# ScalarE's deviation and normalisation of the next group, placed behind the copy of the third tile instead of the second

## The chip, the cores and the metric

The kernel runs on one core of a Trainium2 chip. The metric is the device time of one execution in microseconds (us), lower is better. Engines are TensorE (PE in the profile, its weight loads PEld), VectorE (DVE), ScalarE (ACT), GpSimd (POOL) and SyncE (SP). Each takes its own instructions in the order in which they are written; semaphores order the engines against each other.

## The reference, cut to what matters

Two transformer layers on x of 2 x 2048 x 256 in fp32, each an attention and a feed-forward part behind modulated layer norms. The change is in the part that joins them: the residual of layer 0's experts, layer 1's first norm, and the projection to queries, keys (with rotary embedding) and values.

```python
x = x + gb * _L0_ffn_ref(h, ...)                 # experts: two rows of weights and outputs per token
h = _layernorm(x, axis=-1) * (1 + ca) + sa       # layer 1
qkv = (h @ Wqkv).reshape(b, l, 3, H, DH)
q = q * cos + rotate_half(q) * sin
k = k * cos + rotate_half(k) * sin
```

## The kernel before

The program is a row of stages, one `nc.Block` each, which follow each other. `stage_project` is the one that the change touches. It treats 4096 tokens as 32 tiles of 128, in NG = 8 groups of G = 4 tiles (groups 0 to 7 and tiles 0 to 3 below). The loops are unrolled, and the order on each engine is the order of the code; nothing else schedules it.

The work of a group g, by engine and line:

- GpSimd gathers the two expert outputs per token (`gather`, L1161), two groups ahead, and scales the mixed update (`update`, L1170).
- ScalarE and VectorE mix the two outputs into `c_mix` (`mix_first` L1283, `mix_second` L1194), for group g + 2, near the end of group g.
- VectorE adds the update to x and takes the statistics of the next group (`residual`, L1207, L1210, L1213). ScalarE takes the square root (`deviation`, L1287), VectorE the inverse and the shift (`inverse`, L1217, L1219), and ScalarE normalises four tiles (`normalise`, L1295, 4 instructions of 128x256). TensorE transposes them (L1372, 8 instructions), and ScalarE brings them to SBUF with the modulation applied (`turned`, L1302).
- Per tile, `project(g, s)` on TensorE multiplies by the weights: queries and keys (L1384, 4 matmuls) into `qk_ps`, values (L1389, 4 matmuls) into `v_ps`. Each of these is a single PSUM buffer. ScalarE copies them out (`copies(g, s)`: `queries_keys` L1311, `values` L1315). VectorE applies the rotary embedding (`rotate(g, s)`, L1226, L1227, L1228, L1232), and TensorE turns the result to channels first (`turn_channels`, L1379, 4 transposes).
- At the end of the group ScalarE rounds the turned tiles to their high parts (`high`, L1325; in groups 2 and 6 also `c_kept`, L1329), and VectorE makes the remainders (`remainders`, L1246). SyncE writes them to DRAM (L1146).

Waits that matter here: `project(g, s)` of tile 1, 2 and 3 waits on `qk_read`, which ScalarE raises when it has copied tile s - 1 out of `qk_ps`. Tile 1's also waits on `low_ready`, the remainders of the group before. VectorE's order inside group g is: rotate tile 1, residual and inverse of group g + 1, rotate tiles 2 and 3, mixing of group g + 2, remainders, rotate tile 0 of group g + 1. `turned` waits on the transposes of the next group, and `high` on the last `turn_channels`.

Of the kernel before, what the change touches and what calls it, by code (L numbers as in the profile page):

```python
# [1086 lines left out]
def stage_project(k):  # L1087
    nc, io = k.nc, k.io
    with ExitStack() as ctx:
# [40 lines left out]
        with nc.Block() as block:  # L1130
            @block.sync
            def _(sp):
                sp.dma_start(gb0[:], k.modrow_dram[0][:, GBI, :].partition_broadcast(P)).then_inc(w_in, 16)
                sp.dma_start(k.mods[:].rearrange("p b m d -> p (b m d)"),
                             k.modrow_dram[1].rearrange("b m d -> (b m d)").partition_broadcast(P)).then_inc(w_in, 16)
                sp.dma_start(wqkv[:], io["L1_Wqkv"].rearrange("(c p) n -> p c n", p=P)).then_inc(w_in, 16)
                sp.dma_start(rope[:].rearrange("p a t d -> p (a t) d"), io["rope"].rearrange("a (t p) d -> p (a t) d", p=P)).then_inc(w_in, 16)

                for a, m in enumerate((SA, CA)):
                    for b in range(B):  # L1140
                        sp.dma_start(modT[:, a, b, :], k.modrow_dram[1][b, m, :].rearrange("(c p) -> p c", p=P), allow_slow_non_contiguous=True).then_inc(w_in, 16)
                sp.nop().then_inc(parts_out, 16 * 2 * DC)
                for g in range(NG):
                    for c in range(2 * DC):
                        sp.wait_ge(low_ready, g * 2 * DC + c + 1)
                        sp.dma_start(k.qk_dram[c, :, :, bass.ts(g, GT)].rearrange("a p n -> p a n"), parts[:, c].bitcast(F32)).then_inc(parts_out, 16)  # L1146
                    if g % GB == 3:
                        for c in range(DC):
                            sp.wait_ge(dlow_ready, g // GB + 1)
                            sp.dma_start(k.kd_dram[c, :, :, bass.ts(g // GB, GT)].rearrange("a p n -> p a n"),  # L1150
                                         dparts[:, c].bitcast(F32)).then_inc(dparts_out, 16)
                sp.wait_ge(parts_out, 16 * 2 * DC * (NG + 1))
                sp.wait_ge(dparts_out, 16 * DC * B)
# [121 lines left out]
            @block.scalar  # L1275
            def _(act):
                def mix_first(i, u):

                    g = i * 2 + u
                    act.wait_ge(y_in[u], 16 * 2 * G * (i + 1))  # L1280
                    act.wait_ge(mix_used, g + 1)
                    for s in range(G):
                        nc.scalar.activation(mix[:, s, :], Y[:, u, s, 0, :], ACT.Copy, scale=k.wts[:, 0, bass.ds(g * G + s, 1)]).then_inc(first_ready, 1)  # L1283

                def deviation(g):
                    act.wait_ge(stats_ready, (g + 1) * G)
                    nc.scalar.activation(std[:], mv[:, :, 1], ACT.Sqrt, bias=k.eps[:, 0:1]).then_inc(std_ready, 1)  # L1287

                def normalise(g):

                    act.wait_ge(minus_ready, g + 1)

                    act.wait_ge(hT_done, g + 1)
                    for s in range(G):
                        nc.scalar.activation(xn[:, s, :], k.x[:, bass.ds(g * G + s, 1), :].rearrange("p o d -> p (o d)"), ACT.Identity,  # L1295
                                             bias=minus[:, s:s + 1], scale=std[:, s:s + 1]).then_inc(xn_ready, 1)

                def turned(g):

                    act.wait_ge(hT_done, g + 2)  # L1300
                    for c in range(DC):
                        nc.scalar.activation(hT[:, c, :], hT_ps[:, c, :], ACT.Identity, bias=modT[:, 0, g // GB, c:c + 1],  # L1302
                                             scale=modT[:, 1, g // GB, c:c + 1]).then_inc(hT_ready, 1)

                def queries_keys(g, s):

                    t = g * G + s
                    act.wait_ge(qk_done, t + 1)
                    if t >= 2:
                        act.wait_ge(rot_ready, t - 1)  # L1310
                    nc.scalar.copy(qk[:, s % 2].rearrange("p h d -> p (h d)"), qk_ps[:]).then_inc(qk_read, 1)  # L1311

                def values(g, s):
                    act.wait_ge(v_done, g * G + s + 1)
                    nc.scalar.copy(k.v[:, bass.ds(g * G + s, 1), :, :].rearrange("p t h d -> p (t h d)"), v_ps[:, 0:D]).then_inc(v_read, 1)  # L1315

                def high(g):

                    act.wait_ge(T_done, (g + 1) * G)
                    act.wait_ge(parts_out, 16 * 2 * DC * (g + 1))  # L1320
                    for c in range(2 * DC):
                        if g % GB == 3 and c == DC:

                            act.wait_ge(more_ready, g // GB + 1)
                        nc.scalar.activation(parts[:, c, 0, :], T_ps[:, c, :], ACT.Copy, scale=0.25 if c < DC else 1.0).then_inc(hi_ready, 1)  # L1325
                        if g % GB == 2 and c >= DC:
                            if g >= GB:
                                act.wait_ge(more_ready, g // GB)
                            nc.scalar.copy(kept[:, c - DC, :], T_ps[:, c, :]).then_inc(kept_ready, 1)  # L1329
                    if g % GB == 3:  # L1330
                        if g >= GB:
                            act.wait_ge(dparts_out, 16 * DC * (g // GB))
                        nc.scalar.copy(dparts[:, :, 0, :], more[:]).then_inc(hi_ready, 1)

                def copies(g, s):
                    queries_keys(g, s)
                    values(g, s)

                act.wait_ge(w_in, 128)
                mix_first(0, 0)  # L1340
                deviation(0)
                normalise(0)
                mix_first(0, 1)
                turned(0)
                copies(0, 0)
                for g in range(NG):
                    ahead = g + 1 < NG
                    copies(g, 1)
                    if ahead:
                        deviation(g + 1)  # L1350
                        normalise(g + 1)
                    copies(g, 2)
                    copies(g, 3)
                    if g + 2 < NG:
                        mix_first((g + 2) // 2, g % 2)
                    if ahead:
                        turned(g + 1)
                    high(g)
                    if ahead:
                        copies(g + 1, 0)  # L1360
# [954 lines left out]
```

## Time and profile before

| | us |
|---|---|
| median of 3 runs | 2735.09 (2734.47 to 2736.35) |
| profiled execution | 2739.56 |
| its span | 2737.7 |
| TensorE busy in the span | 2324.2 (85%) |
| VectorE busy | 1888.4 (69%) |
| ScalarE busy | 1560.1 (57%) |
| GpSimd busy | 484.4 (18%) |

The profile is one execution. Each engine's busy time is a sum over all stages; the projection stage with its groups lies between 795 and 990 us of the span. The rows on which the prediction rests stand in a section below.

### The profile page before, as it was taken

What the parts mean: (1) busy time and instruction counts of PE and PEld (TensorE: products, weight loads), DVE (VectorE), ACT (ScalarE), POOL (GpSimd) and SP (SyncE); (2) the same over time, 40 slices, a digit from 0 to 9 for tenths busy, and PEclk for the clock granted to TensorE, in tenths of its full rate; (3) what the DMA queues carried; (4) which work ended last, traced back from release to release, by engine and by line L of the source; (5) the groups of instructions that cost most, each with busy time, mean ns of one, the idle gap of its engine ahead of it and who ended that gap; (6) DMA issues with size and microseconds to landing.
All of it is one profiled execution on the core that took longest, in us unless ns stands there. A gap on an engine that the chain in (4) does not pass through costs nothing. (4 is left out here: it accounts for less than half of the span.)

```text
span 2737.7 us, 35743 instructions
## 1 busy us (share of the span) xinstructions
PE 2324.2 (85%) x12274; PEld 1206.8 (44%) x12274; DVE 1888.4 (69%) x4438; ACT 1560.1 (57%) x2086; POOL 484.4 (18%) x475
## 2 busy tenths in 40 slices
PE   5968799999947747999999999999999999678886
PEld 2667756666624423333333333333333333245554
DVE  3557623333336748888888888888888886389896
ACT  2324111111124424888888888888888888555552
POOL 0023211111154210000000000000000000177775
PEclk8965589999978866999999999999999999899998
DMA  7633111111144361313323332332332330177776
GB/s 233 214 88 99 56 39 46 45 45 47 46 116 137 125 133 27 57 36 61 62 45 48 61 54 39 61 57 36 61 61 39 54 61 25 63 221 224 248 225 178
DMA packets 127228, 244.46 MB, mean 89 GB/s; under 512 B 29991, under 2 KB 70439, under 8 KB 120651
## 3 DMA queue, kind: packets, MB, share of 16 engines
q1 hardware_dynamic: 89770, 147.78, 24.2%
q0 software_dynamic: 27056, 85.09, 10.6%
q10 hardware_dynamic: 10224, 9.31, 1.0%
q8 instruction: 101, 1.65, 0.3%
q14 instruction: 77, 0.62, 0.1%
HBM read 187.67 MB, written 53.37 MB: 88 GB/s over the span
## 5 line engine op out<-in xcount | busy, mean ns | idle before, releaser
L1620 DVE TENSOR_REDUCE t_peak<-t_mx_ps 128x2 f32<-128x1024 f32 (+1 forms) x896 | 936.6, 1069 | 198.7 <-PE t_mx_ps L1717 188.4
L1680 ACT ACTIVATE t_p<-t_sT_ps 128x1024 f32<-128x1024 f32 x1024 | 991.5, 1022 | 128.9 <-PE t_sT_ps L1742 128.8
L1717 PE MATMUL t_mx_ps<-t_k,t_q 48*128 48x512 f32 x1792 | 503.9, 442 | 87.4 <-DVE t_peak L1620 87.4
L1753 PE MATMUL t_pv_ps<-t_p,t_v 128*32 128x512 f32 x4096 | 546.4, 605 | 0.7 <-ACT t_p L1680 0.6
L1742 PE MATMUL t_sT_ps<-t_q,t_k 50*128 50x512 f32 x2048 | 485.3, 440 | 15.2 <-DMA t_q<-t_negT 11.0
L1742 PEld LDWEIGHTS t_sT_ps<-t_q,t_k 50*128 50x128 f32 x2048 | 205.2, 185 | 351.9 <-ACT t_p L1680 281.4
L1717 PEld LDWEIGHTS t_mx_ps<-t_k,t_q 48*128 48x128 f32 x1792 | 221.0, 190 | 303.7 <-DVE t_peak L1620 233.6
L1917 POOL DMA_INDIRECT p_Y<-in_L_table_dram,p_sl x256 | 258.2, 1009 | 225.6 <-DVE p_sl L2002 149.1
L1591 POOL COPY t_v<-v 128x256 f32<-128x256 f32 x32 | 12.7, 400 | 1213.6 <-PE t_pv_ps L1753 1213.6
L1055 DVE TENSOR_TENSOR e_fuse<-e_u_ps,e_silu 128x512 f32<-128x512 f32 x71 | 49.1, 692 | 204.1 <-PE e_u_ps L989 204.1
L1688 ACT ACTIVATE t_gain<-t_sT_ps 128x1024 f32<-128x1024 f32 x128 | 131.1, 1024 | 102.0 <-PE t_sT_ps L1717 102.0
L1616 DVE CUSTOM_DVE_ANT_0 t_sums<-t_mx_ps,t_gain 128x512 f32<-128x512 f32 x256 | 174.3, 681 | 0.0
L1753 PEld LDWEIGHTS t_pv_ps<-t_p,t_v 128*32 128x32 f32 x4096 | 80.6, 108 | 182.3 <-issue 180.8
L2182 PE MATMUL p_out_ps<-p_Y,p_diag 128*128 128x256 f32 x512 | 124.3, 398 | 33.5 <-ACT p_diag L2109 33.2
L1033 ACT COPY e_y<-e_y_ps 128x256 f32<-128x256 f32 x71 | 26.4, 373 | 202.4 <-PE e_y_ps L998 202.4
L989 PE MATMUL e_g_ps<-wg,e_xT 128*128 x284 | 135.6, 600 | 0.6 <-issue 0.6
L998 PE MATMUL e_y_ps<-wd,e_fuseT 128*128 x568 | 134.3, 379 | 0.9 <-DVE e_fuseT L1059 0.9
L989 PE MATMUL e_u_ps<-wu,e_xT 128*128 x284 | 134.2, 595 | 0.0
L958 POOL DMA_INDIRECT e_x<-h_dram,e_sl x73 | 69.1, 947 | 353.7 <-DVE e_sl L1063 350.7
L2182 PEld LDWEIGHTS p_out_ps<-p_Y,p_diag 128*128 128x128 f32 x512 | 100.5, 199 | 67.0 <-ACT p_diag L2109 46.7
L1027 ACT ACTIVATE e_silu<-e_g_ps 128x512 f32<-128x512 f32 x71 | 42.4, 597 | 152.4 <-PE e_g_ps L989 152.4
L2172 PE MATMUL p_sim_ps<-wsim,p_hT 128*128 128x512 f32 x256 | 120.0, 614 | 10.8 <-ACT p_hT L2093 10.8
(227 smaller groups left out, 2729.1 us busy)
## 6 DMA issues: line engine op xcount, KB each, us to landing
t_q<-qk_dram SPq DMA_DIRECT2D x192, 128.0 KB, 4.9
t_k<-qk_dram SPq DMA_DIRECT2D x192, 128.0 KB, 7.8
qk_dram<-c_parts SPq DMA_DIRECT2D x32, 512.0 KB, 4.1
ys_dram<-e_y ACTq DMA_DIRECT2D x71, 128.0 KB, 1.7
od_dram<-t_o SPq DMA_DIRECT2D x128, 64.0 KB
od<-od_dram SPq DMA_DIRECT2D x16, 512.0 KB, 5.7
t_kd<-kd_dram SPq DMA_DIRECT2D x192, 32.0 KB, 7.9
x_res<-in_L_attn_x_dram SPq DMA_DIRECT2D x1, 4096.0 KB, 20.7
```

Of the source, the lines that this page charges most:

```text
L989: mm = nc.tensor.matmul(ps[:], XT[:, w, c, :], weight[:, bass.ds(e, 1), c, :], start=(c == 0), stop=(c == DC - 1))
L998: mm = nc.tensor.matmul(y_ps[:, 0:D], fuseT[:, c, :], k.wd[:, bass.ds(e, 1), c, :], start=(c == 0), stop=(c == FC - 1))
L1616: nc.vector.tensor_tensor_reduce(sums[:], mx_ps[:, 2, :], gain[:, jm % 2, GAINING.index(tile), :], 1.0, LOWEST, ALU.add, ALU.max, peak[:, ...
L1620: nc.vector.reduce_max(peak[:, w, at:at + count], mx_ps[:, 0:2, :] if count == 2 else mx_ps[:, 2:3, :], AX.X).then_inc(mx_read, 1)
L1680: nc.scalar.activation(probs[:, kt % 2, hf * 1024:(hf + 1) * 1024].rearrange("p (j n) -> p j n", n=512), sT_ps[:, slot], ACT.Exp).then_inc ...
L1688: nc.scalar.activation(gain[:, jm % 2], sT_ps[:, slot], ACT.Relu).then_inc(e_done, 1)
L1717: return nc.tensor.matmul(to, q[half:half + ROWS, u, m * P:(m + 1) * P], keys[half:half + ROWS, u], start=True, stop=True)
L1742: mm = nc.tensor.matmul(sT_ps[:, slot, j, :], kk[half:half + ROWS + PARTS, u, kt * P:(kt + 1) * P], q[half:half + ROWS + PARTS, u, qb * 51 ...
L1753: mm = nc.tensor.matmul(pv_ps[j * VW:(j + 1) * VW, :], v[:, u, kt, :], probs[:, kt % 2, j * 512:(j + 1) * 512], start=(kt == 0), stop=(kt ...
L1917: nc.gpsimd.indirect_dma_start(Y[:, u, j, :], None, io["L1_table"], bass.IndirectOffsetOnAxis(ap=sl[:, u, j:j + 1], axis=0)).then_inc(y_in ...
L2172: mm = nc.tensor.matmul(sim_ps[:, u % 2, n * 512:(n + 1) * 512], hT[:, c, u * P:(u + 1) * P], k.wsim[:, c, n * 512:(n + 1) * 512], start=( ...
L2182: mm = nc.tensor.matmul(out_ps[:, 0:D], diag[:, v % 2, j, :], Y[:, v, j, D:], start=(j == 0), stop=(j == PH - 1))
```

## The change

Inside ScalarE's loop over the groups, `copies(g, 2)` stands ahead of `deviation(g + 1)` and `normalise(g + 1)` instead of behind them. That is all:

```diff
                 for g in range(NG):
                     ahead = g + 1 < NG
                     copies(g, 1)
+                    copies(g, 2)
                     if ahead:
                         deviation(g + 1)
                         normalise(g + 1)
-                    copies(g, 2)
                     copies(g, 3)
                     if g + 2 < NG:
                         mix_first((g + 2) // 2, g % 2)
```

ScalarE's order in group 0, as a difference between before (-) and the change (+). `c_qk` and `v` are the two copies of a tile, `c_std` the deviation, `c_xn` the normalisation; the name behind "waits" is the semaphore (`c_st` statistics, `c_minus` the shift, `c_rot` a rotated tile):

```order
 L1311 COPY c_qk<-c_qk_ps 128x512 [waits c_qk]
 L1315 COPY v<-c_v_ps 128x256 [waits c_v]
+L1311 COPY c_qk<-c_qk_ps 128x512 [waits c_rot,c_qk]
+L1315 COPY v<-c_v_ps 128x256 [waits c_v]
 L1287 ACTIVATE c_std<-c_mv,eps 128x4 [waits c_st]
 L1295 ACTIVATE c_xn<-x_res,c_minus,c_std 128x256 [waits c_hT,c_minus]
 L1295 ACTIVATE c_xn<-x_res,c_minus,c_std 128x256 x3
-L1311 COPY c_qk<-c_qk_ps 128x512 [waits c_rot,c_qk]
-L1315 COPY v<-c_v_ps 128x256 [waits c_v]
 L1311 COPY c_qk<-c_qk_ps 128x512 [waits c_rot,c_qk]
 L1315 COPY v<-c_v_ps 128x256 [waits c_v]
```

The copies of tile 2 have moved from behind the normalisation of the next group to ahead of its deviation; those of tile 3 have stayed behind it. The same piece stands in groups 0 to 6; group 7 has no next group and is as it was.

TensorE's order is the same in both. This is its piece in group 0 from the products of tile 2 on (`c_qkr` is raised by the copy of queries and keys, `c_vr` by that of the values):

```order
L1384 MATMUL c_qk_ps<-c_wqkv,c_hT 128x512 [waits c_qkr]
L1384 MATMUL c_qk_ps<-c_wqkv,c_hT 128x512
L1389 MATMUL c_v_ps<-c_wqkv,c_hT 128x256 [waits c_vr]
L1389 MATMUL c_v_ps<-c_wqkv,c_hT 128x256
L1379 MATMUL c_T_ps<-ident,c_rot 128x128 [waits c_rot]
L1379 MATMUL c_T_ps<-ident,c_rot 128x128 x3
L1384 MATMUL c_qk_ps<-c_wqkv,c_hT 128x512 [waits c_qkr]
L1384 MATMUL c_qk_ps<-c_wqkv,c_hT 128x512
L1389 MATMUL c_v_ps<-c_wqkv,c_hT 128x256 [waits c_vr]
L1389 MATMUL c_v_ps<-c_wqkv,c_hT 128x256
L1379 MATMUL c_T_ps<-ident,c_rot 128x128 [waits c_rot]
```

Nothing moved here: the second pair of L1384 is tile 3, which waits for the copy of tile 2, and the last row is the turning of tile 2, which waits for its rotation.

## Rows read from the trace of the kernel before

**Rows 1.** Windows, group 1: length, then busy us of each engine, clock, DMA share, GB/s.
```profile
core 0: us, PE busy (x) PEld busy (x) DVE busy (x) ACT busy (x) POOL busy (x), PEclk, DMA share, GB/s
830.94:854.19 23.25, 16.75 (x57) 10.12 (x57) 15.74 (x37) 10.87 (x24) 10.95 (x9) 0.85 0.41 135
```

**Rows 2.** Waits of the stage: who waited for whom, us in total, times, longest.
```profile
PE c_qk_ps L1384 <- ACT c_qk L1311: 36.3, 8, 5.0
```

**Rows 3.** Timeline of group 1: start us, us, engine, line, operation [idle before <- releaser].
```profile
838.86 1.03 PE L1389 MATMUL c_v_ps<-c_wqkv,c_hT 128*128 128x256 f32 x4
839.72 0.60 PE L1379 MATMUL c_T_ps<-ident,c_rot 128*128 128x128 f32 x4
...
841.96 0.30 ACT L1287 ACTIVATE c_std<-c_mv,eps 128x4 f32<-128x4 f32 x1 [4.69 <-DVE c_mv L1213]
842.70 2.07 ACT L1295 ACTIVATE c_xn<-x_res,c_minus,c_std 128x256 f32<-128x256 f32 x4 [0.44 <-DVE c_minus L1219]
844.68 0.56 ACT L1311 COPY c_qk<-c_qk_ps 128x512 f32<-128x512 f32 x1
845.15 0.36 ACT L1315 COPY v<-c_v_ps 128x256 f32<-128x256 f32 x1
845.28 0.69 DVE L1226 TENSOR_TENSOR c_t<-c_qk,c_rope 128x512 f32<-128x512 f32 x1 [2.61 <-ACT c_qk L1311]
845.30 3.78 PE L1384 MATMUL c_qk_ps<-c_wqkv,c_hT 128*128 128x512 f32 x4 [4.98 <-ACT c_qk L1311]
846.67 0.69 DVE L1232 TENSOR_TENSOR c_rot<-c_t 128x512 f32<-128x512 f32 x1
848.87 1.91 PE L1389 MATMUL c_v_ps<-c_wqkv,c_hT 128*128 128x256 f32 x4
849.12 0.59 ACT L1311 COPY c_qk<-c_qk_ps 128x512 f32<-128x512 f32 x1 [3.60 <-PE c_qk_ps L1384]
851.09 1.71 ACT L1283 ACTIVATE c_mix<-c_y,wts 128x256 f32<-128x256 f32 x4
851.43 1.04 PE L1372 MATMUL c_hT_ps<-ident,c_xn 128*128 128x128 f32 x8
852.70 1.43 ACT L1302 ACTIVATE c_hT<-c_hT_ps,c_modT 128x512 f32<-128x512 f32 x2
852.91 1.67 DVE L1194 SCALAR_TENSOR_TENSOR c_mix<-c_y,wts,c_mix 128x256 f32<-128x256 f32 x4 [1.02 <-ACT c_mix L1283]
854.03 2.05 ACT L1325 ACTIVATE c_parts<-c_T_ps 128x512 fp32r<-128x512 f32 x4
854.19 1.98 PE L1384 MATMUL c_qk_ps<-c_wqkv,c_hT 128*128 128x512 f32 x4 [1.29 <-ACT c_hT L1302]
854.73 2.48 DVE L1246 SCALAR_TENSOR_TENSOR c_parts<-c_T_ps,c_parts 128x512 fp32r<-128x512 f32 x4
```

**Rows 4.** Timeline, the same moments in groups 2 and 6.
```profile
867.94 0.56 ACT L1311 COPY c_qk<-c_qk_ps 128x512 f32<-128x512 f32 x1
875.16 1.67 DVE L1194 SCALAR_TENSOR_TENSOR c_mix<-c_y,wts,c_mix 128x256 f32<-128x256 f32 x4 [0.17 <-ACT c_mix L1283]
...
960.85 0.56 ACT L1311 COPY c_qk<-c_qk_ps 128x512 f32<-128x512 f32 x1
969.96 1.57 ACT L1325 ACTIVATE c_parts<-c_T_ps 128x512 fp32r<-128x512 f32 x3
```

**Rows 5.** TensorE's clock: four windows, columns as in rows 1, and a timeline row.
```profile
827.54:830.94 3.40, 1.82 (x17) 1.54 (x16) 2.36 (x7) 3.36 (x8) 0.00 (x0) 1.00 0.00 0
844.50:845.00 0.50, 0.00 (x0) 0.00 (x0) 0.00 (x0) 0.50 (x2) 0.14 (x1) 0.58 0.20 74
912.50:913.00 0.50, 0.00 (x0) 0.00 (x0) 0.33 (x2) 0.10 (x1) 0.21 (x1) 0.85 1.27 352
1015.00:1065.00 50.00, 30.95 (x76) 12.70 (x76) 40.81 (x55) 5.38 (x5) 0.00 (x0) 0.50 0.25 34
...
910.17 0.60 PE L1379 MATMUL c_T_ps<-ident,c_rot 128*128 128x128 f32 x4
```

**Rows 6.** DMA issues of the stage: median us from issue to landing.
```profile
c_y<-ys_dram,c_sl POOLq DMA_INDIRECT x48, 3.0
```

## The prediction

> **What bounds the kernel now.** I looked first at the stage that the diff touches and asked what holds its period. The kernel runs on one core, and its stages follow each other, so time saved in the projection stage is saved at the end. The window over one group of four tiles shows the stage's shape: 23.25 us, in which TensorE, the busiest engine, has 16.75 us of work [rows 1]. So the period is set by a chain of waits, not by an engine. The list of waits names it: TensorE waits 36.3 us in all for ScalarE's copy of queries and keys, in 8 pieces, the longest 5.0 us [rows 2]. Seven of them are alike, one in each group that has a next one.
>
> The timeline of group 1 (groups counted from 0) shows where a piece comes from [rows 3]. TensorE ends tile 2's value product and the turning of tile 1 at about 840.3. It cannot start tile 3, since `project(g, 3)` waits until tile 2 has been copied out of the one PSUM buffer. Tile 2's result is there at about 839.1 (the copies start 0.25 us after the value product begins, as at 848.87 and 849.12). But ScalarE stands in front of that copy in the deviation of group 2, whose statistics come only at 841.9, then in the normalisation (842.70, 2.07 us). The copy starts at 844.68, and TensorE restarts at 845.30. I call this moment, the first copy behind the normalisation, the **mark**. The pause costs a second time: the clock has fallen meanwhile (the half microsecond from 844.50 has 0.58 [rows 5]), so tile 3 takes 3.78 and 1.91 us where 1.98 and 1.03 are the warm times [rows 3]. ScalarE gets tile 3 only at 849.12. From the mark to VectorE's mixing of the next-but-one group (852.91) it is 8.23 us, to TensorE's next group (854.19) 9.51 us.
>
> **The change, part by part.** Nothing is added or removed. In seven groups ScalarE's two copies of tile 2 move ahead of the deviation and four normalisations. The orders of TensorE, VectorE, GpSimd and SyncE stay; the moved step issues no transfer and passes no queue but ScalarE's own.
>
> *Tile 2's copies, now ahead.* The first starts at 839.1 and ends at 839.7, the second follows the value product (ends 839.89) and is done by about 840.3. The statistics are ready at 841.9, so ScalarE is free 1.6 us before the deviation may begin: the deviation is not delayed and the mark stays at 844.68. This slack is the cover of the moved work; if it were gone, each microsecond beyond it would delay the mark by as much.
>
> *TensorE's tile 3.* It starts behind the turning of tile 1, at about 840.2, warm, and is done at about 843.0, 1.7 us before the mark. The 5.0 us pause and the 3.57 us to the value product both go from the path.
>
> *VectorE.* Its order is unchanged, but tile 2 is there when it comes out of the inverse. Rotation of tile 2 runs from 842.7 and takes 2.08 us (845.28 to 847.36 in the rows of before), to 844.8. Tile 3 is copied at the mark, so its rotation starts where tile 2's did, 845.28, and ends at 847.36. The mixing can start at 847.4. Its input, ScalarE's first mixing, starts right behind the value copy (845.15 + 0.36 = 845.5) and ends at 847.2, which is just in time. So the mixing moves from 852.91 to 847.4: **5.5 us earlier**.
>
> *TensorE and ScalarE behind it.* The turning of tile 2 waits for the rotation (844.8), the eight transposes of group 2 follow at 845.3 and end at 846.3. ScalarE comes to them at 847.1, so they don't hold it (before: 852.70, 5.6 later). The turning of tile 3 follows its rotation: 847.4 to 848.1, ahead of the high parts, which start at 848.4. The remainders on VectorE then start at 849.2, with the first high part done at 849.0. Both engines are moved by about the same amount; VectorE by a little less, and since TensorE's tile 1 of the next group waits for its remainders, 5.5 us is what I take. What is late next is VectorE's own line: inverse, rotation, the copy of tile 3, rotation, mixing, remainders.
>
> *The seven groups.* Group 1 stands for 0, 1 and 5, which have the same work and the same cold tile: 3 x 5.5 = 16.5. Group 2 came back to the warm clock earlier: 7.22 us from mark to mixing against 8.23 [rows 4], so 1.0 less: 4.5. Groups 3 and 4 I put halfway between, at 5.0 each, 10.0; this is an estimate. Group 6 has no mixing: its high parts start 9.11 us behind the mark [rows 4]; after the change they wait for the turning of tile 3, which ends 3.4 us behind it: 5.7. **Sum: 16.5 + 4.5 + 10.0 + 5.7 = 36.7 us.** Were all groups like the least or the best, it would be 7 x 4.5 = 31.5 or 7 x 5.7 = 39.9.
>
> The profiled execution took 2739.56 us; less 36.7 that is 2702.9. It lies 4.5 above the median of the runs, 2735.09, and on that scale the forecast is **2698.4 us**.
>
> *Cover on the queues.* The period falls from 23.3 to about 17.7 us. GpSimd's share of a group is 10.95 us [rows 1], so it still fits; its gathers land 3.0 us after their issue [rows 6] and are used by the mixing more than a period later. Nothing else waits for what moved.
>
> **The clock is the uncertain term.** Between tile 3's value product (done 843.0) and the next group's projection (848.5) TensorE would do only transposes: 16 of them, with pauses of 1.9 and 1.1 us. What do the rows say? In the trace TensorE once had 3.40 us with nothing but 16 transposes and short pauses, 1.82 us busy, and the clock stayed at 1.00, the 2.4 GHz level [rows 5]. In group 4 it stopped at 910.77, and the half microsecond from 912.50 already has 0.85: the clock fell 2.1 us after the stop [rows 5]. My stretch, 5.5 us with transposes in its middle, lies between the two. I take the clock as staying up, since it resembles the first row more: the engine works, rests and works again, and is not left alone for 5 us as in group 4.
> The Trainium skill speaks against it: TensorE: Matmul & The Clock Gate, Part 4 (PE-mode transpose), says that transposes don't count as activity for the clock gate as matmuls do. By that rule the whole 5.5 us would be rest, and the clock would be down in most groups, which is the first rival; by the row of the 16 transposes it would not.
>
> **The rivals.**
> 1. *The clock falls during the transposes.* Then the next group's tile 0 runs at 1.2 GHz: 3.78 + 1.91 against 1.98 + 1.03 is 2.7 us more. Warm, it would be done at 851.4, and the remainders, for which tile 1 waits too, at 851.7; so 0.3 is hidden and 2.4 us are lost. In all seven groups that is 16.8: 2698.4 + 16.8 = **2715.2**. If it also slows the transposes themselves, some more. For it: the 2.1 us of group 4. Against it: the 3.40 us row.
> 2. *A wait takes the place of the one removed, in part:* TensorE reaches tile 2 late (cold), its copies overrun the slack of 1.6 us and push the deviation. One cold tile is 2.7 us late, 1.1 beyond the slack, 7.7 us in seven groups: **2706**. It needs a cold TensorE in the middle of a group, where it is busy without a break; it would come on top of rival 1.
> 3. *The stage is slower.* TensorE never gets back to 2.4 GHz, because its work is now broken by waits at every tile. In attention's first part it was busy 30.95 of 50 us and stayed at 0.50 [rows 5]. All cold, a group needs 4 x 5.5 us for the tiles (3.78 + 1.91 less the overlap of 0.2) and about 5.5 for the 24 transposes (twice four times 0.60 and 1.04, less what overlaps), 27.5 us against 23.25: 4.2 more, seven times 29: **2764**. It decides from the point where no tile triple runs warm. Against it: tiles 0 to 2 follow each other without a long pause and restore the clock in every group of before.
> 4. *The change does nothing:* the copies do not come early, because tile 2 itself is late. The order of rows shows that they do move, and 839.1 is far ahead of 844.68. **2735**.
>
> **How the numbers follow.** Forecast 2698.4 has 0.70, with its own range 2695 to 2704 from the two ends of the sum. Rival 1 has 0.18 (in some or all groups, 2701 to 2718), rival 2 has 0.06, rival 3 has 0.03, rival 4 has 0.03. The range goes from 2694 to 2716, which takes in the forecast's ends and rival 1 in all groups at its plain price. A difference of 0.2% is 5.5 us, about what a measurement of this kernel can tell from no change: faster 0.94, same 0.03, slower 0.03.
>
> **What the changed profile would show.** TensorE's waits for the copy of queries and keys fall from 36.3 us in 8 pieces to about 1.5 in one. VectorE no longer waits for tile 2 behind the inverse. ScalarE's copy behind the normalisation is tile 3's, and its mixing follows 0.7 us behind the mark. The group takes 17.7 us instead of 23.25, with clock near 1.00 instead of 0.85. The waits of the channel turning for the rotation grow by about 3 us a group (1.9 and 1.1) and cost nothing. If the first product of a group takes 3.78 us, rival 1 holds; if the deviation starts right behind a copy with no idle time before it, rival 2. I am wrong if the mark moves against the end of the statistics, or if the mixing waits for Y or for the transposes of the next group.

## The result, and the profile after

| | median, us | runs |
|---|---|---|
| before | 2735.72 (2734.47 to 2736.62) | 4 |
| change | 2700.22 (2697.03 to 2701.20) | 4 |

The ratio is 0.9864 with a 95% interval of 0.9851 to 0.9877: 37 us faster (33.6 to 40.8); the two medians alone differ by 35.5. The forecast was 2698.4 in a range of 2694 to 2716. The profiled execution after took 2700.87 us, its span is 2699.1.

The windows over whole groups, from one group's first product to the next one's, columns as in [rows 1]. First the change, all groups (group 7 to its last remainder):

```profile
core 0: us, PE busy (x) PEld busy (x) DVE busy (x) ACT busy (x) POOL busy (x), PEclk, DMA share, GB/s
805.25:824.71 19.46, 15.97 (x56) 9.57 (x56) 13.66 (x32) 8.98 (x20) 9.41 (x9) 0.88 0.22 63
824.71:842.50 17.79, 13.92 (x56) 8.41 (x57) 15.63 (x37) 10.86 (x24) 11.03 (x9) 1.00 0.52 177
842.50:860.30 17.80, 13.92 (x56) 8.41 (x57) 15.63 (x37) 10.88 (x24) 11.05 (x9) 1.00 0.53 177
860.30:878.47 18.17, 13.92 (x56) 8.41 (x56) 15.81 (x37) 11.62 (x26) 10.18 (x9) 1.00 0.52 174
878.47:897.80 19.33, 14.11 (x57) 8.33 (x57) 17.90 (x39) 11.72 (x25) 11.21 (x9) 1.00 0.62 217
897.80:915.37 17.57, 13.91 (x56) 8.40 (x56) 15.45 (x36) 10.85 (x24) 2.37 (x1) 1.00 0.33 121
915.37:932.43 17.06, 13.76 (x57) 8.48 (x57) 14.42 (x33) 9.32 (x19) 2.36 (x1) 1.00 0.33 123
932.43:952.83 20.40, 12.72 (x50) 7.51 (x48) 15.54 (x26) 9.79 (x19) 0.00 (x0) 0.93 0.38 141
...
790.90:952.83 161.93, 114.20 (x448) 69.09 (x448) 132.26 (x292) 92.44 (x191) 66.81 (x55) 0.93 0.42 143
```

The same view of before, its last groups and the stage as a whole:

```profile
947.11:970.11 23.00, 16.69 (x56) 10.06 (x56) 14.36 (x33) 9.37 (x20) 2.36 (x1) 0.85 0.24 91
970.11:990.14 20.03, 12.83 (x48) 7.62 (x48) 15.54 (x26) 9.61 (x19) 0.00 (x0) 0.95 0.39 144
...
791.66:990.14 198.48, 130.98 (x448) 77.78 (x448) 133.08 (x292) 92.30 (x191) 66.45 (x55) 0.84 0.34 117
```

The last line of each is the projection stage, from the first mixing to VectorE's last remainder: 198.48 against 161.93, **36.55 us less**. I call the length of this window the *stage length* below. Group 1 went from 23.25 [rows 1] to 17.79, the clock in it from 0.85 to 1.00. TensorE's busy time fell by 2.8 us in that group with the same matmuls: it is the cold tile that is gone. VectorE's is the same. It is now the busiest engine, 15.63 of 17.79 us.

The timeline of group 1 after the change, the moments of [rows 3]:

```profile
833.05 0.59 ACT L1311 COPY c_qk<-c_qk_ps 128x512 f32<-128x512 f32 x1 [1.78 <-PE c_qk_ps L1384]
833.91 0.37 ACT L1315 COPY v<-c_v_ps 128x256 f32<-128x256 f32 x1 [0.28 <-PE c_v_ps L1389]
834.15 1.88 PE L1384 MATMUL c_qk_ps<-c_wqkv,c_hT 128*128 128x512 f32 x4
835.96 0.30 ACT L1287 ACTIVATE c_std<-c_mv,eps 128x4 f32<-128x4 f32 x1 [1.67 <-DVE c_mv L1213]
836.58 0.68 DVE L1226 TENSOR_TENSOR c_t<-c_qk,c_rope 128x512 f32<-128x512 f32 x1
838.68 0.56 ACT L1311 COPY c_qk<-c_qk_ps 128x512 f32<-128x512 f32 x1
838.72 0.65 PE L1379 MATMUL c_T_ps<-ident,c_rot 128*128 128x128 f32 x4 [1.82 <-DVE c_rot L1232]
839.34 0.69 DVE L1226 TENSOR_TENSOR c_t<-c_qk,c_rope 128x512 f32<-128x512 f32 x1 [0.68 <-ACT c_qk L1311]
839.41 1.71 ACT L1283 ACTIVATE c_mix<-c_y,wts 128x256 f32<-128x256 f32 x4
841.47 1.68 DVE L1194 SCALAR_TENSOR_TENSOR c_mix<-c_y,wts,c_mix 128x256 f32<-128x256 f32 x4
842.50 1.98 PE L1384 MATMUL c_qk_ps<-c_wqkv,c_hT 128*128 128x512 f32 x4 [0.36 <-ACT c_hT L1302]
```

Tile 2 is copied at 833.05, right behind its product, and TensorE starts tile 3 at 834.15 without a pause and warm. ScalarE then idles 1.67 us for the statistics. The mark is at 838.68, now tile 3's copy. The mixing starts 2.79 us behind it (8.23 before, 2.7 forecast), the next group 3.82 (9.51 before). The waits of the stage answer to [rows 2]:

```profile
PE c_T_ps L1379 <- DVE c_rot L1232: 23.0, 15, 1.9
PE c_qk_ps L1384 <- ACT c_qk L1311: 1.8, 1, 1.8
```

TensorE's wait for ScalarE's copy went from 36.3 us to 1.8. Its waits for rotated tiles are now 23.0 us (3.1 before) and cost nothing, since VectorE sets the period.

### The profile page after: what moved, and what is told of

Its sections match the earlier page's. It is cut to its first block and busy times, and to the rows that moved or that the text cites. A ratio compares the mean times of both kernels' runs of the same rounds, so it can differ in the third digit from the quotient of the medians.

```text
span 2699.1 us, 35743 instructions
## 1 busy us (share of the span) xinstructions
PE 2311.5 (86%) x12274; PEld 1199.8 (44%) x12274; DVE 1887.7 (70%) x4438; ACT 1561.0 (58%) x2086; POOL 486.0 (18%) x475
```

## The experiments

The runs after the whole program differ by more than the stage does: the change was run and profiled again (change_again) beside warm_matmuls_5, fill12 and late_low, with a span of 2704.0 against 2699.1 and a stage length of 161.49 against 161.93. So I read each kernel's stage length in its profile beside its median.

### How much of the gain is the clock?

Three kernels keep before's order and its pause, and fill the pause with useless work for TensorE: ten matmuls (warm_matmuls), five (warm_matmuls_5) or forty transposes (warm_transposes). The diffs are against before.

```diff
                     for s in range(1, G):
+                        if s == 3 and ahead:
+                            for n in range(10):      # warm_matmuls_5: range(5)
+                                nc.tensor.matmul(hT_ps[:, n % 2, :], wqkv[:, 0, 0:P], wqkv[:, 1, 0:512], start=True, stop=True)
                         pe.wait_ge(qk_read, g * G + s)
```
```diff
+                        if s == 3 and ahead:
+                            for n in range(40):
+                                nc.tensor.transpose(hT_ps[:, n % 2, 0:P], k.ident[:], k.ident[:])
```

> The kernel before with its old order, but ten extra matmuls of 512 columns (results never used, written to the idle PSUM tile c_hT_ps) fill TensorE's pause before tile 3 in groups 0 to 6. The pause stays, only the clock is kept up. Theory: the 5.5 us of a group are about half pause and half cold clock. With tile 3 warm its two copies come 1.8 and 2.7 us earlier, the mixing behind the mark at about 5.6 us instead of 8.2; sum over the groups 3 x 2.7 + 1.7 + 2.2 + 2.0 + 2.9 = about 17 us, 2718 us. Rival: only the pause matters, the clock adds nothing to the chain, 2735 us. Other rival: the matmuls themselves delay tile 3, slower than before.

> As warm_matmuls, but the pause is filled with forty extra transposes of 128x128 (results never used). Theory, from the row of before in which 16 transposes with short pauses left the clock at 1.00: transposes hold the clock as matmuls do, tile 3 is warm, about 17 us faster than before, 2718 us, the granted clock 1.00 through the groups. Rival, the rule of the Trainium skill (TensorE: Matmul & The Clock Gate, Part 4) that transposes don't count as matmuls do: the clock falls as in the kernel before, tile 3 takes 3.78 us, 2735 us.

> As warm_matmuls with five extra matmul calls; each was found to be two instructions of 0.43 us, so ten calls filled 8.6 us and overran the pause of 5.0; five fill 4.3 us. Theory: as warm_transposes, 16 to 17 us less than before in the projection stage, 2719 us, tile 3 warm. Rival: the extra work on TensorE is itself what made warm_matmuls slow, no gain, 2736 us.

| kernel | median, us | ratio to before (95%) |
|---|---|---|
| warm_matmuls | 2744.53 | 1.0027 (1.0014 to 1.0041) |
| warm_transposes | 2722.00 | 0.9934 (0.9909 to 0.9959) |
| warm_matmuls_5 | 2713.73 | 0.9917 (0.9897 to 0.9936) |

The stage windows of warm_matmuls, warm_transposes and warm_matmuls_5, in this order:

```profile
789.05:994.31 205.26, 172.82 (x588) 96.15 (x588) 133.07 (x292) 92.34 (x191) 66.44 (x56) 0.95 0.33 113
```
```profile
790.66:972.62 181.96, 145.33 (x728) 100.41 (x728) 133.07 (x292) 92.37 (x191) 66.55 (x55) 0.94 0.37 127
...
836.63:841.77 5.14, 4.53 (x43) 4.29 (x41) 2.10 (x11) 2.89 (x7) 3.57 (x4) 1.00 0.37 104
...
841.77 1.98 PE L1384 MATMUL c_qk_ps<-c_wqkv,c_hT 128*128 128x512 f32 x4 [0.61 <-ACT c_qk L1311]
```
```profile
789.62:971.27 181.65, 144.59 (x518) 82.26 (x518) 133.05 (x292) 92.24 (x191) 66.28 (x55) 0.94 0.37 127
```

warm_matmuls missed, by my sizing: each call is two instructions (140 more than before in the stage for 70 calls), so the filler took 8.6 us, more than the pause, and delayed tile 3. With half of it, and with transposes, the stage is 16.8 and 16.5 us shorter than before, as expected (17). So **about 16.5 of the 36.6 us are the clock, and about 20 the pause itself.**

The transposes settle the point on which my first rival hung. The window from 836.63 to 841.77 holds only the end of before's own transposes and the forty extra ones, and the clock is 1.00 throughout; tile 3 behind it takes 1.98 us. Forty transposes without a pause between them hold the 2.4 GHz level here. The Trainium skill (TensorE: Matmul & The Clock Gate, Part 4, PE-mode transpose) says that they don't count as activity as matmuls do; in this case the measurement decides against it. It does not speak for a stretch with rests in it, like the one in the change; fill7 and fill12 below do.

### Do the groups add up?

The changed order in the odd groups alone; the diff is against the change.

```diff
                     copies(g, 1)
-                    copies(g, 2)
+                    if g % 2:
+                        copies(g, 2)
                     if ahead:
                         deviation(g + 1)
                         normalise(g + 1)
+                    if g % 2 == 0:
+                        copies(g, 2)
                     copies(g, 3)
```

> The changed order in groups 1, 3 and 5 alone, the old one in 0, 2, 4 and 6. Theory: each group saves its own share and hands nothing on, 5.5 + 5.2 + 5.6 = 16 us, 2719 us; in the profile the changed groups take 17.6 to 18.3 us and the others 22 to 25. Rival: the gain depends on the clock of the neighbouring groups, so a changed group between old ones saves clearly less (3 us or under), 2726 us or more.

2719.51 us, ratio 0.9933 (0.9907 to 0.9958). Two groups and the stage:

```profile
829.36:846.93 17.57, 13.92 (x56) 8.42 (x57) 15.42 (x37) 10.87 (x24) 11.05 (x9) 1.00 0.53 179
846.93:870.38 23.45, 16.46 (x56) 9.74 (x56) 15.95 (x38) 10.84 (x24) 10.92 (x9) 0.85 0.40 135
...
790.16:972.25 182.09, 123.22 (x448) 73.55 (x448) 132.67 (x292) 92.21 (x191) 66.26 (x55) 0.87 0.37 127
```

198.48 less 182.09 is 16.4 us for three groups (16 expected). Group 1, between two old ones, takes 17.57, and groups 3 and 5 take 18.12 and 17.57: each changed group saves its own share. The groups left in the old order are less steady. Group 2 takes 23.45 against 22.25 in before, since the clock came back later in it (0.85 for the group against 0.92), and group 6 takes 22.24 against 23.00. Over the four old groups these differences come to 0.2 us.

### How wide is the cover of the moved copies, and what does a falling clock cost?

Extra copies of 128x256 on ScalarE (n = 3, 7 or 12, results unused) stand between tile 2's copies and the deviation of the changed kernel (the diff leaves out the line that declares `fill`):

```diff
                     copies(g, 2)
                     if ahead:
+                        for n in range(7):
+                            nc.scalar.copy(fill[:, n, :], wqkv[:, 0, 0:D])
                         deviation(g + 1)
```

> The changed kernel with three extra copies of 128x256 on ScalarE (results unused), about 0.43 us each, 1.3 us in all, between tile 2's copies and the deviation, in groups 0 to 6. Theory: they lie in the 1.67 us in which ScalarE waits for the statistics, so the time stays at that of the changed kernel, 2700 us (within 1.5). Rival: ScalarE's line is the bound, 7 x 1.3 = 9 us more, 2709 us.

> As fill3 with seven extra copies, about 3.0 us. Theory: 1.67 us are hidden and 1.3 us push the deviation and the mark in each of seven groups, 9 us more than the changed kernel, 2709 us; in the profile the deviation starts right behind the last extra copy. Rival: another engine's work hides it and the time stays at 2700 us.

> As fill7 with twelve extra copies on ScalarE, 12 x 0.307 = 3.7 us ahead of the deviation, 1.9 us more than ScalarE's idle time there. Theory: the mark moves by 1.9 us in each of seven groups, and TensorE's rest ahead of the turning of tile 2 grows from 1.8 to 3.7 us, so the clock falls in every group and the next group's tile 0 is cold; that costs 1.5 us as in the two groups of fill7 where it happened (not the 2.4 of the prediction). 7 x 3.4 = 24 us more than the changed kernel, 2724 us. Rival: only the push counts, 7 x 1.9 = 13 us more, 2713 us.

Medians: fill3 2699.10 (2 runs), fill7 2703.07 (2 runs), fill12 2719.26 (2 runs); ratios to before 0.9857 (0.9828 to 0.9886), 0.9879 (0.9855 to 0.9902), 0.9933 (0.9909 to 0.9958). The stage windows of fill3:

```profile
789.12:950.56 161.44, 113.82 (x448) 68.78 (x448) 132.18 (x292) 98.80 (x212) 66.19 (x55) 0.93 0.42 143
```

Of fill7, with groups 4 and 6, a piece of group 1, and ScalarE's filler and TensorE's transposes in group 1:

```profile
788.73:953.94 165.21, 119.75 (x448) 72.36 (x448) 132.53 (x292) 107.09 (x240) 64.55 (x55) 0.88 0.41 140
876.91:896.70 19.79, 15.96 (x58) 9.27 (x57) 17.89 (x39) 14.02 (x32) 11.20 (x9) 0.89 0.60 212
914.64:933.54 18.90, 15.47 (x57) 9.36 (x57) 14.59 (x33) 11.53 (x26) 2.35 (x1) 0.89 0.30 111
837.00:840.00 3.00, 2.76 (x14) 2.25 (x12) 2.89 (x7) 2.83 (x7) 0.00 (x0) 0.50 0.07 26
...
831.51 2.24 ACT L1353 COPY c_fill<-c_wqkv 128x256 f32<-128x256 f32 x7
833.66 0.29 ACT L1288 ACTIVATE c_std<-c_mv,eps 128x4 f32<-128x4 f32 x1
837.03 1.91 PE L1375 MATMUL c_hT_ps<-ident,c_xn 128*128 128x128 f32 x8
```

Of fill12, with groups 1 and 2, a piece of the end of group 2, and TensorE's rows at the end of group 1:

```profile
788.63:966.92 178.29, 127.58 (x448) 77.96 (x448) 132.86 (x292) 118.53 (x275) 65.24 (x55) 0.84 0.38 130
824.15:843.62 19.47, 14.68 (x56) 8.96 (x57) 15.43 (x36) 14.38 (x35) 9.96 (x9) 0.93 0.48 162
843.62:864.71 21.09, 16.95 (x58) 10.25 (x57) 15.96 (x37) 14.68 (x36) 10.93 (x9) 0.82 0.44 150
861.50:864.50 3.00, 2.62 (x12) 1.98 (x10) 2.93 (x7) 2.98 (x7) 0.00 (x0) 0.50 0.01 3
...
839.84 0.66 PE L1382 MATMUL c_T_ps<-ident,c_rot 128*128 128x128 f32 x4 [3.72 <-DVE c_rot L1233]
840.33 1.45 PE L1375 MATMUL c_hT_ps<-ident,c_xn 128*128 128x128 f32 x8
842.61 1.12 PE L1382 MATMUL c_T_ps<-ident,c_rot 128*128 128x128 f32 x4 [0.84 <-DVE c_rot L1233]
843.62 3.78 PE L1387 MATMUL c_qk_ps<-c_wqkv,c_hT 128*128 128x512 f32 x4
847.20 1.25 PE L1392 MATMUL c_v_ps<-c_wqkv,c_hT 128*128 128x256 f32 x4
```

A copy in the row takes 0.31 us, not the 0.43 that I had taken. Three (0.9 us) cost nothing: 161.44. Seven (2.15 us) overrun the cover, and fill7's deviation starts right behind them; from group 0's mark to group 1's it is 18.16 us against 17.79 in the change, a push of 0.37. The stage grows by 3.3 us against the change's first profile, where 9 were expected, mostly because the copies were shorter than assumed. Seven pushes make 2.6 of it, and the cold tile of group 6 below 1.5. Group 0 gives 0.9 back, since TensorE's clock rose sooner at the start of the stage in this execution (first products 3.44 and 1.03 us against 3.78 and 1.59).

In fill7 the next rival shows itself. Call the time from tile 3's value product to the next group's first product a *stretch*; there are seven. The clock fell in three of them, at the ends of groups 1, 3 and 5. At the end of group 1 the eight transposes took 1.91 us instead of 1.04, and the clock was back for the next product: that cost almost nothing. After the other two the first product, of groups 4 and 6, takes 3.78 us. In group 4 even that costs almost nothing (19.79 against 19.33, the push included). Group 6 takes 18.90 against 17.06: 1.84, of which 0.37 is the push, so 1.5 is the cold tile.

fill12 moved the mark by 1.7 us within group 1 (period 19.47 against 17.79) and lengthened TensorE's rest to 3.72 us. The clock fell in all seven stretches, as expected. But in four of them it was back before the next group's first product, as at the end of group 2, and only groups 2, 4 and 7 begin with a cold one. Group 2 with its cold tile takes 21.09 against group 1's 19.47: 1.6. In all, 178.29 is 16.4 above the change; 7 x 1.7 = 11.9 I put down to the push and the rest, 4.5, to the clock. This split is an estimate, since group 1's own period ends in slowed transposes (8 in 1.45 us). The expected 24 missed because only three groups had the cold tile, and because the push was 1.7, not 1.9.

So rival 1 is a real mechanism, and the change lies close to it: with a rest of 1.7 to 1.9 us the clock stayed up in all seven groups, in both profiled executions of the change and in fill3; with 2.19 us (fill7) it fell in three.

### Is moving more the better?

The copies of tile 3 ahead of the deviation too, against the change:

```diff
                     copies(g, 2)
                     if ahead:
+                        copies(g, 3)
                         deviation(g + 1)
                         normalise(g + 1)
-                    copies(g, 3)
+                    else:
+                        copies(g, 3)
```

> The changed kernel with the copies of tile 3 also ahead of the deviation. Theory: tile 3's value product ends about 1 us after the statistics, so the deviation starts 1.3 us later; in return tile 3's rotation follows tile 2's without a pause (0.7 us less). Sum 0.6 to 0.8 us a group slower than the changed kernel, 5 us, 2705 us. Rival: moving more copies ahead goes on helping, as the move of tile 2 did, 2695 us or less.

2708.56 us, ratio 0.9898 (0.9876 to 0.9920). Its interval touches the change's own, so it is the stage that shows it to be slower. ScalarE's rows in group 1, TensorE's at the ends of groups 1 and 2, the stage, and a piece of the end of group 2:

```profile
838.05 0.37 ACT L1315 COPY v<-c_v_ps 128x256 f32<-128x256 f32 x1 [0.28 <-PE c_v_ps L1391]
838.32 0.30 ACT L1287 ACTIVATE c_std<-c_mv,eps 128x4 f32<-128x4 f32 x1
...
841.08 0.66 PE L1381 MATMUL c_T_ps<-ident,c_rot 128*128 128x128 f32 x4 [3.06 <-DVE c_rot L1232]
...
860.10 1.91 PE L1374 MATMUL c_hT_ps<-ident,c_xn 128*128 128x128 f32 x8
...
789.95:959.59 169.64, 121.84 (x448) 74.62 (x448) 132.48 (x292) 93.95 (x191) 67.77 (x55) 0.87 0.40 136
860.00:863.00 3.00, 2.87 (x14) 2.46 (x12) 2.93 (x8) 2.07 (x5) 0.00 (x0) 0.50 0.01 3
```

The deviation has no idle time before it: it waits for tile 3, not for the statistics. The stage is 7.7 us longer than the change's, 5 were expected. TensorE rests 3.06 us, and the clock fell in four of the seven stretches. After two of them the first product is cold, in groups 1 and 4. In the other two, at the ends of groups 2 and 5, the slowed transposes (1.91 us for 1.04) make ScalarE wait 0.9 us for them, and these groups are 1.6 us longer than in the change without a cold product. That the 2.7 us beyond the expected 5 are the clock is likely by this, but not shown by a run of its own. So the place behind the third tile is a best place between two worse ones, with respect to whole tiles.

### Versions that go further

qk3_between puts only the first copy of tile 3 into the 0.44 us for which ScalarE waits between deviation and normalisation. mix_and_qk3 adds the mixing in the 1.67 us ahead of the deviation. late_low is mix_and_qk3 with a wait of TensorE placed later. The first diff, against the change, shows ScalarE's order in all three, the second TensorE's in late_low.

```diff
                     copies(g, 2)
+                    if g + 2 < NG:                    # mix_and_qk3, late_low
+                        mix_first((g + 2) // 2, g % 2)
                     if ahead:
                         deviation(g + 1)
+                    queries_keys(g, 3)
+                    if ahead:
                         normalise(g + 1)
-                    copies(g, 3)
-                    if g + 2 < NG:                    # mix_and_qk3, late_low
-                        mix_first((g + 2) // 2, g % 2)
+                    values(g, 3)
```
```diff
                     project(g, 0)
-                    if not (isinstance(g, int) and g == 0):
-                        pe.wait_ge(low_ready, g * 2 * DC)
                     for s in range(1, G):
                         pe.wait_ge(qk_read, g * G + s)
                         project(g, s)
+                        if s == 1 and not (isinstance(g, int) and g == 0):
+                            pe.wait_ge(low_ready, g * 2 * DC)
                         turn_channels(g, s - 1)
```

> The changed kernel with tile 3's copy of queries and keys between the deviation and the normalisation, where ScalarE waits 0.44 us for the shift. Theory: VectorE no longer waits 0.68 us for tile 3; ScalarE's normalisation starts about 0.2 us later and with it the mixing's first half, which then decides: 0.5 us a group, 3.5 us faster than the changed kernel, 2697 us. Rival: the later normalisation delays transposes and the next group, no gain, 2700 us.

> As qk3_between, with the first mixing of the group after next (1.7 us) in the 1.67 us in which ScalarE waits for the statistics. Theory: VectorE's own line is then the whole bound from inverse to remainders; the mixing starts 0.7 us earlier than in the changed kernel in groups 0 to 5, and ScalarE is free of 1.6 us at the end of the group: 4.5 to 5.5 us faster than the changed kernel, 2695 us. Rival: Y or the buffer of the mix is not ready so early, the deviation is pushed, 2700 us or slower.

> mix_and_qk3, and TensorE's wait for the remainders moved from ahead of tile 1's products to behind them, ahead of the turning of tile 0, which is what needs it. Theory: tile 1 is then ready when VectorE comes to it, and VectorE no longer waits about 0.7 us in each group: period 16.4 instead of 17.1 us, 5 us less than mix_and_qk3 in the stage, 10 less than the changed kernel, 2691 us. Rival: ScalarE's high parts hold tile 0's copy and so tile 1, period unchanged, 2696 us.

> The changed kernel as it is, for a comparison with late_low on the same chip. 0.9865 of the time before, 2699 us, the projection stage 162 us long.

| kernel | median, us | ratio to before (95%) | stage length, us |
|---|---|---|---|
| change | 2700.22 | 0.9864 (0.9851 to 0.9877) | 161.93 |
| change_again | 2703.43 | 0.9872 (0.9855 to 0.9889) | 161.49 |
| qk3_between | 2695.61 | 0.9855 (0.9836 to 0.9874) | 157.97 |
| mix_and_qk3 | 2699.36 | 0.9866 (0.9850 to 0.9883) | 157.16 |
| late_low | 2692.55 | 0.9837 (0.9819 to 0.9855) | 154.08 |

Group 1 and the stage of late_low:

```profile
821.01:837.43 16.42, 13.87 (x56) 8.33 (x56) 15.62 (x37) 10.86 (x24) 11.78 (x9) 1.00 0.57 192
...
788.24:942.32 154.08, 113.75 (x448) 68.77 (x448) 132.11 (x292) 92.42 (x191) 68.84 (x55) 0.93 0.44 150
```

In the stage each step does about what was expected: 4.0 us less, then 0.8 more, then 3.1 more (5 were expected; the period 16.42 is as expected, but groups 3 and 4 keep 17.16 and 18.67). For the whole program, the intervals of qk3_between and mix_and_qk3 overlap that of the change, so their gain is shown in the stage only; mix_and_qk3 was expected at 2695 and took 2699.36. late_low's median is 10.9 us under the change run beside it, and its interval ends where that of change_again begins (0.9855): the best of these kernels. VectorE is busy for 15.62 of 16.42 us in it, so waits have little left to give in this stage.

## Why the prediction was right

*The bound.* Right: the period was a chain of waits, and the wait named by [rows 2] was the one that went.

*The sum.* By group, forecast and measured (the difference of the periods before and after):

| group | 0 | 1 | 2 | 3 | 4 | 5 | 6, 7 | sum |
|---|---|---|---|---|---|---|---|---|
| forecast | 5.5 | 5.5 | 4.5 | 5.0 | 5.0 | 5.5 | 5.7 | 36.7 |
| measured | 5.5 | 5.5 | 4.5 | 5.2 | 4.8 | 5.7 | 5.6 | 36.6 |

Group 6 itself saved 5.9, and group 7 took 0.4 more, where TensorE waits 1.27 us for the remainders ahead of tile 1 (0.79 before). The forecast had nothing for group 7; that the sum is met to 0.2 us is luck in part, as groups 3 and 4, an estimate, also miss by 0.2 each way. The whole span fell by 38.6; the 2 us beyond the stage lie in stages that the change does not touch, and executions of one kernel differ by as much.

*The cover.* Forecast 1.6 us of idle time ahead of the deviation, measured 1.67, and fill3 and fill7 lie on its two sides.

*Tile 3 warm and without a pause.* Right, and its two parts are now measured: about 20 us pause, 16.5 us clock.

*What is late next.* Right: VectorE's own line, with a wait of 0.68 us for tile 3 left in it. The small size that was off: the mixing follows 2.79 us behind the mark, not 2.7, and the period is 17.8, not 17.7.

*The clock during the transposes.* The level stayed at 1.00 in all seven stretches, as taken. But the reason I gave, likeness to one row, was thin: fill7 shows that 0.4 us more of rest brings it down in three of them. That it stayed up by so little is luck in part. The term that was mis-sized is rival 1's price: 2.4 us a group forecast; measured 1.5 in group 6 of fill7, 1.6 in group 2 of fill12 and next to nothing in group 4 of fill7. I had the value product cold too (1.91 us); it took 1.25 in fill12, since the clock comes back during tile 0. And more was hidden: TensorE waited 0.46 us for the remainders ahead of tile 1 in the changed kernel, where I had 0.3. At 1.5 us in all groups that rival would have given 2709, not 2715. Its added clause, that slowed transposes cost some more, is seen in both_ahead.

*Rival 2,* copies that overrun their cover, is what fill7, fill12 and both_ahead bring about; the change does not. *Rivals 3 and 4* did not happen: no group but the last is slower, and the waits moved as said.

## What to carry to other kernels

Where one engine copies out of a single PSUM buffer and also serves another chain, put the copies ahead of an instruction that will wait anyway, and measure the idle time before that instruction: it is the cover of what you move, and here one whole tile more gave part of the gain back. Count a TensorE pause twice, once for its length and once for the cold work behind it; the two can be told apart by filling the pause with useless work. After such a gain look at how near the next pause lies to the point where the clock falls.

## What the runs showed of the hardware

Transposes alone kept TensorE's clock at 2.4 GHz: 43 of them in 5.14 us at a granted clock of 1.00. A matmul call on fp32 operands of 512 columns was two instructions in the trace, so ten calls filled 8.6 us. Transposes with rests between them did not always keep it: with a first rest of 3.72 us (fill12) the clock fell in all seven stretches, with 3.06 (both_ahead) in four, with 2.19 (fill7) in three, with 1.7 to 1.9 (the change) in none. And a fall does not always show in the next matmul: in four of fill12's seven the clock was back before it, and only the transposes were slow.
